# A chunked selective scan: TensorE adds each product to y one slot behind the scans in place of two

**Profiler page.** One profiled execution on the slowest core, in us unless ns is written; L12 is line 12 of the kernel. 1 busy time (PEld: TensorE's weight loads), 2 busy tenths in 40 slices (PEclk: granted clock), 3 DMA queues, 4 the chain that ended last, 5 costly groups with the idle time before them and its releaser, 6 DMA issues. The chain is left out here.

```text
span 668.8 us, 6266 instructions
## 1 busy us (share of the span) xinstructions
PE 513.3 (77%) x1502; PEld 238.3 (36%) x1502; DVE 542.7 (81%) x975; ACT 369.5 (55%) x632; POOL 477.5 (71%) x449
## 2 busy tenths in 40 slices
PE   3747788777986998798889887989897778637730
PEld 2313333423432443434344343334433343422420
DVE  3069999999999989998999999979999999130111
ACT  3473954576374748674767477736774453234131
POOL 3146686778787857897989798868988887461164
PEclk9858979989998999999989999989998899878565
DMA  3041222113212310221223121212121200000001
GB/s 70 16 159 63 85 90 80 63 66 95 86 41 91 100 64 32 97 65 62 80 65 94 65 78 65 79 63 78 67 78 63 80 32 1 16 0 17 0 0 31
DMA packets 27555, 41.40 MB, mean 62 GB/s; under 512 B 5686, under 2 KB 19200, under 8 KB 27520
## 3 DMA queue, kind: packets, MB, share of 16 engines
q1 hardware_dynamic: 27520, 41.02, 19.0%
HBM read 38.65 MB, written 2.36 MB: 61 GB/s over the span
## 5 line engine op out<-in xcount | busy, mean ns | idle before, releaser
L557 POOL TENSOR_TENSOR prod<-h,csb 128x1024 f32<-128x1024 f32 x128 | 302.7, 2366 | 85.1 <-issue 44.4
L1071 PE MATMUL y_ps<-prod,ident 128*128 128x512 f32 x512 | 252.7, 617 | 1.7 <-DVE yg L814 1.7
L714 ACT ACTIVATE decay<-dt,nega 128x512 f32<-128x512 f32 x256 | 166.7, 711 | 13.3 <-DVE h L888 13.1
L1071 PEld LDWEIGHTS y_ps<-prod,ident 128*128 128x128 f32 x512 | 101.6, 199 | 84.2 <-issue 78.2
L1062 PE MATMUL b_ps<-S,sel 99*128 99x512 bf16 x128 | 51.5, 404 | 63.4 <-DVE h L888 63.1
L880 DVE TENSOR_TENSOR bu_ps<-b_ps,dx 128x512 f32<-128x512 f32 x128 | 86.8, 678 | 3.0 <-POOL dx L501 3.0
L880 DVE TENSOR_TENSOR b_ps<-b_ps,dx 128x512 f32<-128x512 f32 x128 | 88.3, 690 | 0.5 <-POOL dx L501 0.5
L888 DVE TENSOR_TENSOR_SCAN h<-decay,carry,bu_ps 128x512 f32<-128x512 f32 x64 | 81.4, 1272 | 0.0
L888 DVE TENSOR_TENSOR_SCAN h<-decay,carry,b_ps 128x512 f32<-128x512 f32 x64 | 80.4, 1256 | 0.0
L888 DVE TENSOR_TENSOR_SCAN h<-decay,bu_ps 128x512 f32<-128x512 f32 x64 | 77.5, 1211 | 0.0
L888 DVE TENSOR_TENSOR_SCAN h<-decay,b_ps 128x512 f32<-128x512 f32 x64 | 76.5, 1195 | 0.0
(11 more groups left out here) (135 smaller groups left out, 626.8 us busy)
## 6 DMA issues: line engine op xcount, KB each, us to landing
csb<-c_rows SPq DMA_DIRECT2D x64, 512.0 KB, 3.7
xa<-in_L_attn_x_dram SPq DMA_DIRECT2D x8, 256.0 KB, 4.9
xres<-in_L_attn_x_dram SPq DMA_DIRECT2D x8, 256.0 KB, 4.8
out_dram<-ob SPq DMA_DIRECT2D x8, 256.0 KB, 2.4
win_n<-in_L_attn_W_in_dram SPq DMA_DIRECT2D x1, 256.0 KB, 3.0
c_rows<-coef SPq DMA_DIRECT2D x8, 32.0 KB, 1.6
w<-in_L_ffn_W_dram SPq DMA_DIRECT2D x3, 48.0 KB
w<-in_L_ffn_W_dram SPq DMA_DIRECT2D x1, 144.0 KB
```

The lines of the kernel that those rows point to most:

```text
L557: last = nc.gpsimd.tensor_tensor(prod[:, u % RING, :, :], h[:, u % RING, :, :], cbc, ALU.mult)
L714: nc.scalar.activation(decay[:, place, i, :], dt[:, par, i, :], ACT.Exp, scale=nega[:, i, u:u + 1]).then_inc(s["decay_ready"], 1)
L1071: last = nc.tensor.matmul(y_ps[i][:, :], ident[:, :], prod[:, u % RING, i, :], start=(u == 0), stop=(u == NS - 1))
```

**Starting point.**

| | before |
|---|---|
| median of 3 runs | 672.21 us |
| the profiled execution, its own time | 670.49 us |
| its span in the profile | 668.8 us |
| VectorE busy (DVE) | 542.7 us, 81% |
| TensorE busy (PE) | 513.3 us, 77% |
| GpSimd busy (POOL) | 477.5 us, 71% |
| ScalarE busy (ACT) | 369.5 us, 55% |
| additions to y, L1071 | 252.7 us busy in 512 records |

**Computes.**

```python
xz = rmsnorm(x) @ W_in.T;  x_s, z = split(xz)
xc = silu(causal_conv4(x_s) + conv_b)
B, C, log_dt = split(xc @ W_x.T)
dt = softplus(log_dt @ W_dt.T + b_dt)
# for each of 16 states s, over time t:
#   h[s] = exp(dt * A[s]) * h[s] + dt * B[s] * xc
#   y   += h[s] * C[s]
y = (y + xc * D) * silu(z)
out = residual + y @ W_out.T
```

**Modification.**

`PE_LAG` goes from 2 to 1. In slot u TensorE now adds the product of slot u-1, so that the last product of a chunk is added in slot 0 of the next step instead of in slot 1, and the first product of a chunk in slot 1 instead of in slot 2. The place of the spreads and of all pieces in TensorE's list, and the lists of the other engines, stay as they are.

```diff
 RING = 4
-PE_LAG = 2
+PE_LAG = 1
```

**Forecast.** Between 60 and 540 us it took VectorE to bound the kernel. From 672.2 us, less at most 9.9 (gate waits, one drain addition), plus 4.9 (seven boundaries), it got 667.2 us and predicted 667.5 us, range 661 to 674 us.

**After the run.** The edit cost 1.4% of the run time.

| | before | after |
|---|---|---|
| median of 4 runs | 671.53 us (670.27 to 672.84) | 681.12 us (680.26 to 681.69) |
| ratio | | 1.0142, 95% interval 1.0117 to 1.0166 |
| span of the profiled execution | 668.8 us | 679.5 us |
| last scan ends at | 565.6 us | 577.0 us |

The span grew by 10.7 us and the end of the last scan by 11.4 us, so the loss lies in the eight scan steps; the drain behind them is 0.7 us shorter.

The account below looks back on a forecast made before the run.

Parts of the forecast that it names:

- a gate that no longer waits: At four chunk ends, adding the last product one slot earlier removes VectorE's wait for TensorE: 8.0 us gained.
- one addition less in the drain: In the drain, one addition of 1.88 us leaves the path ahead of the last chunk's gate.
- a cost of 0.7 us at each of seven boundaries between chunks: New VectorE waiting before slot 4, as TensorE's first addition waits for the gate: 4.9 us in all.
- The rival named in the forecast: Boundary stall of about 4 us uses most TensorE slack; late spreads add 2 us per chunk: 681 us; slower: 0.19.
- the B row for slot 4: After the gate TensorE owes about 4.1 us before VectorE's slot 4; VectorE's slot 3 is about 3.4 us.

**Why the prediction was wrong.**

**What it forecast.** 667.5 us, from a gate that no longer waits (8.0 us; the gate is VectorE's piece that reads the finished y of a chunk), one addition less in the drain (1.9 us), and a cost of 0.7 us at each of seven boundaries between chunks. Measured were 681.12 us, 1.0142 times before (1.0117 to 1.0166).

**What was right.** The gate's wait went: the four waits of 8.0 us are zero, and the gate in the drain waits 1.7 us in place of 3.4; the whole drain became 0.7 us shorter, not 1.9. TensorE does stand at the first addition of each chunk until the gate is done: 19.8 us in seven waits, where it was 1.7 us before. The rival named in the forecast, TensorE without the slack to take the stall, gave 681 us, and that is the time; but it put the loss on late B rows (which TensorE spreads for VectorE's multiplies) over several slots, and those account for 5.2 us of VectorE's waits only, near the 4.9 us that the sum already had for them.

**The step that failed: the price of the stall.** The forecast counted one consumer of TensorE's lateness, the B row for slot 4, and priced it at 0.7 us; all later ones it put at nothing. The main cause of the slower kernel is one of these: the stall, TensorE standing at the first addition of a chunk until the gate is done, is ahead of the second half of the first convolution. From there a chain runs through the rest of the convolutions on TensorE, then from their result `xc` through ScalarE's ordered list to its piece `hib`, and to `rem1`, VectorE's piece in slot 9, which reads `hib`. Before the change, `hib` was done only 0.2, -0.3, 0.2 and 0.6 us ahead of VectorE in chunks 3 to 6. So there was next to nothing to hide a delay in: in chunk 4 the addition waited 1.52 us for the gate, `xc` and `hib` came 1.7 us later into the chunk while VectorE, without its gate wait, was there 0.9 us sooner, and `rem1` waited 2.92 us in place of 0.30. In chunks 1 and 2, where `hib` had about 2 us to spare, the stalls were 4.2 and 4.0 us. Over the kernel `rem1` waited 11.9 us longer (24.8 against 12.9). With the late B rows, 5.2 us, that is 17.1 us lost against 8.0 us gained at the four gates. The scans ended 11.4 us later; the 2.3 us between the two are mostly delays too small to be marked.

**What shows it.** With all additions as in the change but the first one back in slot 2, the kernel took 669.4 us. With all additions as in the change and the gate moved up to slot 1, so that the first addition finds it nearly done, it took 669.1 us. Either removal of the stall alone gives back about 12 us, more than the whole loss (the kernel before took 670.8 us beside them). The other suspect, additions that wait for GpSimd's products because they follow by one slot only, is ruled out as the cause: in the first of these kernels TensorE still waited 13.0 us for products, 11.1 us of it after `hib` of that chunk had been made, so that it could not delay `rem1`. That the loss goes by way of `hib` is read from the times in the traces; no kernel was made in which `hib` alone was late.

**A second step: where the gain comes from.** The forecast saw that TensorE was late there and counted the whole wait of the gate as time to be had. But VectorE's next place to wait, `rem1`, hung on the same late TensorE, and an earlier gate pays only if the chain to slot 9 moves up too. With the last addition alone moved to slot 0 and the rest as before, the kernel took 664.7 us, ratio 0.9904 (0.9881 to 0.9927): the addition fills a hole in which TensorE waits for VectorE's `oh`, and one addition less stands between that hole and the last convolution half. In the change this is undone, because every other product moves up a slot as well and an addition comes back there: `hib` of chunk 4 ended 40.20 us into the chunk with the last addition alone moved, and 41.80 us with the others a slot closer too and the first in slot 2. Of the change's parts, the early last addition is worth about 6 us (664.7 against 670.8); the first addition in slot 1, with all others a slot closer, lost 16.4 us against that kernel.

**What made the stall longer than it looks.** In chunk 2 TensorE waited 4.00 us for the gate and then ran at a low clock. Windows of the kernel after (us, busy of each engine with its instructions, granted clock, DMA):

```profile
173.90:178.30 4.40, 0.42 (x2) 0.01 (x1) 4.40 (x6) 0.00 (x0) 3.46 (x3) 0.90 0.21 72
178.30:185.00 6.70, 6.68 (x10) 2.82 (x11) 4.45 (x12) 0.04 (x1) 4.42 (x7) 0.56 0.09 31
```

and its instructions:

```profile
178.32 3.75 PE L1071 MATMUL y_ps<-prod,ident 128*128 128x512 f32 x4 [4.00 <-DVE yg L814]
...
181.87 3.06 PE L943 MATMUL w_ps<-xT,winT 128*128 128x512 f32 x4
...
185.18 0.70 DVE L880 TENSOR_TENSOR bu_ps<-b_ps,dx 128x512 f32<-128x512 f32 x1 [2.39 <-PE b_ps L1062]
```

After 4 us almost without work the granted clock was 0.56 on average over the next 6.7 us, that is 5.9 us of them at the lower level of 1.2 GHz. The Trainium skill says in "TensorE: Matmul & The Clock Gate", section "What's actually happening", that the throttled state is the default and activity releases it; this trace agrees, with the clock at 1.00 through the same window of the kernel before, where TensorE was busy 4.06 of the 4.40 us. The addition took 3.75 and the convolution half 3.06 us, where 1.88 us each is usual at 2.4 GHz, so the pair cost about 3 us more, and the B row behind them held VectorE for 2.39 us. That chunk lost 4.2 us, the most of all. In chunks 1 and 7, after waits of 4.24 and 5.25 us, the addition took 3.41 and 3.75 us. In chunks 3 to 6, with waits of 1.5 to 1.6 us, no addition ran slow, and `rem1` waited 1.2 to 2.9 us all the same; how much of the whole loss is the clock's, no run separates. The chance of 0.19 that the forecast gave to a slower kernel was too small for a change that puts a wait for VectorE into the middle of TensorE's ordered list.

**What to carry to other kernels.**

A wait inside an engine's ordered list delays everything behind it, not only the next thing that the busiest engine reads: follow each piece behind the wait to the first place where the busiest engine needs it, and read how much it had to spare there. The way there can run along another engine's ordered list: in chunk 4 ScalarE, once it had `xc`, needed 15.8 us to the end of `hib` in both kernels, and the product that `hib` reads had been done for longer. A wait on the busiest engine that vanishes is a gain only if the later waits that depend on the same late engine move up as well. When one constant moves several things, try them apart: here the last addition alone was a gain of 1%, and together with all the others it was a loss of 1.4%.

**What was not expected of the hardware.**

The granted clock fell during a single wait of 4.0 us, and for 5.9 of the next 6.7 us, in which TensorE worked without a break, it was at the lower level; a product took up to twice its time. A wait of 4 us thus cost TensorE about 7 us. In chunk 4, where the same wait lasted 1.52 us, the addition behind it took 1.96 us, about its usual 1.88.

The length of the wait alone does not tell whether this happens. In the kernel before, TensorE waited 2.5 us for `oh` in chunks 4, 5 and 6. In chunks 4 and 5 the convolution half behind it took 1.96 and 1.95 us; in chunk 6 the clock fell (instructions, and a window with the granted clock behind the five engines):

```profile
441.32 2.86 PE L943 MATMUL w_ps<-xT,winT 128*128 128x512 f32 x4 [2.52 <-DVE oh L850]
443.98 1.85 PE L1024 MATMUL w_ps<-xm,w 128*99 128x512 f32 x2
...
442.20:445.60 3.40, 3.40 (x5) 1.07 (x4) 2.41 (x3) 0.00 (x0) 2.56 (x5) 0.50 0.46 154
```

The longest of the four gate waits before the change, 3.3 us, is that of this chunk; the others were 1.4 to 1.8 us. The two products above took 4.7 us together, where the same two took 3.0 us in chunk 5. So, by estimate, 1.7 us of the 8.0 us came from the clock there and not from the order of the work. After the change the clock did not fall in this place, and chunk 6 is the one chunk that became shorter, by 0.4 us.
